# The first loads of a four-layer conditional residual kernel, issued by other engines in another order, and one PE stage moved ahead of another

**Profile.** How to read it: one execution, slowest core, us unless ns; L and a number is a source line. 1 busy time by engine, 2 the same in 40 slices (tenths; PEclk the granted TensorE clock), 3 DMA queues, 4 the chain that set the end, 5 groups by cost and what they waited for, 6 DMA issues and landing times.

```text
span 236.1 us, 3384 instructions
## 1 busy us (share of the span) xinstructions
PE 227.5 (96%) x1162; PEld 190.1 (81%) x1162; DVE 137.3 (58%) x224; ACT 112.3 (48%) x180; POOL 34.4 (15%) x30
## 2 busy tenths in 40 slices
PE   7699999999999999999999999999999999999994
PEld 7599798877888898687788888888878888888993
DVE  1449669698758829946867528842734471226222
ACT  2567864685647644236468533255455353222220
POOL 4224102102004440500000000100033421000000
PEclk9999999999999999999999999999999999999999
DMA  4786574446367642110140000000410000003202
GB/s 137 198 299 100 79 106 104 73 66 107 57 96 119 82 73 26 17 15 0 27 65 0 0 4 1 0 0 0 69 22 0 0 0 3 0 0 59 33 0 89
DMA packets 65042, 12.56 MB, mean 53 GB/s; under 512 B 60650, under 2 KB 64578, under 8 KB 65026
## 3 DMA queue, kind: packets, MB, share of 16 engines
q1 hardware_dynamic: 63298, 11.17, 26.2%
q10 hardware_dynamic: 1600, 1.18, 1.9%
q0 software_dynamic: 128, 0.01, 0.0%
HBM read 10.24 MB, written 2.10 MB: 52 GB/s over the span
## 4 chain that ended last, share of the span: by engine, by line
PE 70%; SPq 20%; issue 4%; DMA 3%; DVE 2%; ACT 1%
PE hid_ps L672 10%; PE hid_ps L674 10%; PE hid_ps L673 10%; PE acc L672 8%; PE acc L673 8%; PE acc L674 8%; SPq L580 5%; SPq L559 5%; SPq L528 3%; PE pairs L677 2%; PE acc L873 2%; PE acc L874 2%; PE acc L872 2%; DMA b_raw<-in_L_cond_b_dram 2%; SPq L508 1%
## 5 line engine op out<-in xcount | busy, mean ns | idle before, releaser
L1052 ACT ACTIVATE hid_hi<-hid_ps 128x512 fp32r<-128x512 f32 x32 | 19.1, 598 | 57.1 <-PE hid_ps L674 57.1
L1215 DVE SCALAR_TENSOR_TENSOR hid_lo<-hid_ps,hid_hi 128x512 fp32r<-128x512 f32 x32 | 21.9, 685 | 28.9 <-ACT hid_hi L1052 28.9
L1047 ACT ACTIVATE hid_hi<-hid_ps,bias 128x512 fp32r<-128x512 f32 x32 | 22.0, 688 | 32.1 <-PE hid_ps L674 31.9
L1073 DVE TENSOR_TENSOR hid_lo<-hid,hid_hi 128x512 fp32r<-128x512 f32 x32 | 22.6, 706 | 17.4 <-ACT hid L1050 17.2
L672 PE MATMUL hid_ps<-res_hi,wi_hi 128*128 128x512 f32 x64 | 25.5, 398 | 0.5 <-DVE hid_lo L1215 0.5
L672 PE MATMUL hid_ps<-res_hi,fc_hi 128*128 128x512 f32 x64 | 25.6, 400 | 0.4 <-DVE res_lo L1179 0.3
L672 PE MATMUL acc<-hid_hi,fc_hi 128*128 128x512 f32 x64 | 25.6, 401 | 0.0
L674 PE MATMUL hid_ps<-res_hi,wi_lo 128*128 128x512 f32 x64 | 25.4, 396 | 0.0
L673 PE MATMUL acc<-hid_lo,fc_hi 128*128 128x512 f32 x64 | 25.4, 396 | 0.0
L674 PE MATMUL hid_ps<-res_hi,fc_lo 128*128 128x512 f32 x64 | 25.4, 396 | 0.0
L673 PE MATMUL hid_ps<-res_lo,fc_hi 128*128 128x512 f32 x64 | 25.4, 396 | 0.0
(11 more groups left out here) (161 smaller groups left out, 448.6 us busy)
## 6 DMA issues: line engine op xcount, KB each, us to landing
out_dram<-out_tok SPq DMA_DIRECT2D x24, 64.0 KB, 2.0
raw<-in_L_cond_fc_w_dram SPq DMA_DIRECT2D x2, 512.0 KB, 5.4
raw<-in_L_cond_wi_dram SPq DMA_DIRECT2D x16, 64.0 KB, 2.3
raw<-in_L_cond_wo_dram SPq DMA_DIRECT2D x32, 32.0 KB, 2.0
x_tok<-in_x_dram SPq DMA_DIRECT2D x16, 64.0 KB, 2.3
x_tok<-in_x_dram ACTq DMA_DIRECT2D x1, 512.0 KB, 3.6
raw<-in_L_cond_weight_dram SPq DMA_DIRECT2D x2, 256.0 KB, 3.4
raw<-in_L_cond_fc_w_dram ACTq DMA_DIRECT2D x1, 512.0 KB, 4.2
```

Of the source, the lines that this page charges most:

```text
L1047: fn(dst, hid_ps[:, arg % 2], ACT.Gelu, bias=bias_fc1(j)).then_inc(hid_hi_s, 1)
L1052: fn(dst, hid_ps[:, arg % 2], ACT.Relu).then_inc(hid_hi_s, 1)
L1073: return v.tensor_tensor(lo, whole, hi.bitcast(F32), ALU.subtract)
L1215: v.scalar_tensor_tensor(out=hid_lo[:, s], in0=hid_ps[:, arg % 2], scalar=0.0, in1=hid_hi[:, s].bitcast(F32), op0=ALU.max, op1=ALU.subtrac ...
```

**Timings so far.**

| | us |
|---|---|
| median of 3 runs | 237.87 |
| lowest and highest | 236.86, 239.31 |
| the profiled execution's own time | 237.73 |
| its span in the profile | 236.1 |
| PE busy | 227.5 (96%) |
| VectorE busy | 137.3 (58%) |
| ScalarE busy | 112.3 (48%) |
| GpSimd busy | 34.4 (15%) |

**Task.**

```python
def L0(x, subj, W, b):                       # conditional linear
    return einsum('bnh,boh->bno', x, W[subj]) + b[subj][:, None, :]

def L1(x, lang, W1, b1, W2, b2, gamma, beta):  # conditional adapter, then layer norm
    h = relu(einsum('bsh,bha->bsa', x, W1[lang]) + b1[lang][:, None, :])
    y = x + einsum('bsa,bah->bsh', h, W2[lang]) + b2[lang][:, None, :]
    return layernorm(y) * gamma[lang][:, None, :] + beta[lang][:, None, :]

def L2(x, exp, fc1_w, fc1_b, fc2_w, fc2_b, experts_w, experts_b):   # MLP with an expert part
    h = gelu(x @ fc1_w.T + fc1_b)
    return concat([h @ fc2_w.T + fc2_b, einsum('bnh,bph->bnp', h, experts_w[exp]) + experts_b[exp]])

def L3(x, subj, wi, wo, lora...):            # MLP with common and expert LoRA terms
    ...
x = x + L0(x, i7, ...); x = x + L1(x, i8, ...); x = x + L2(x, i15, ...); x = x + L3(x, i7, ...)
```

**Modification.** ScalarE keeps only the load of x's first tile. SyncE issues w1's two loads right after the first weight, then the rows of b0, the adapter's w2, the first half of fc1, x's second tile, gamma, the first part of fc2, beta and the second half of fc1. GpSimd issues the rows of b1 and b2, ahead of the other bias rows that it already issued. b1 and b2 get semaphores of their own. In the plan, l1a of tile 0 comes ahead of b0 of batch 0. No matmul, activation or vector operation is added or left out.

```diff
-            ("w_hi", w0_), ("w_lo", w0_), ("b0", 0), ("l1a", 0), ("w_adapt", 0), ("b_fold", 0), ("h1", 0),
+            ("w_hi", w0_), ("w_lo", w0_), ("l1a", 0), ("b0", 0), ("w_adapt", 0), ("b_fold", 0), ("h1", 0),
...
         def b1_load(q, lang, b):
...
-                        b1[bass.ds(lang, 1)].unsqueeze(1).to_broadcast([1, 2, A])).then_inc(b0_loaded[b], 16)
+                        b1[bass.ds(lang, 1)].unsqueeze(1).to_broadcast([1, 2, A])).then_inc(b1_loaded[b], 16)
...
         def b2_loads(q, lang, b):
...
-            q.dma_start(row_raw[A:2 * A:BLOCK, 1, :], b2[bass.ds(lang, 1)].to_broadcast([2, D])).then_inc(rows_loaded[b], 16)
+            q.dma_start(row_raw[A:2 * A:BLOCK, 1, :], b2[bass.ds(lang, 1)].to_broadcast([2, D])).then_inc(b2_loaded[b], 16)
...
             load_piece(PIECE_NO[(0, "w0")])
+            sp.wait_ge(lang_loaded, 16)
+            lang = [sp.value_load(idx[0:1, B:B + 1], min_val=0, max_val=w1.shape[0] - 1)]
+            w1_loads(sp, lang[0], 0)
             sp.wait_ge(rows_zero, 1)
             b0_loads(sp, subj[0], 0)
-            sp.wait_ge(lang_loaded, 16)
-            lang = [sp.value_load(idx[0:1, B:B + 1], min_val=0, max_val=w1.shape[0] - 1)]
-            b1_load(sp, lang[0], 0)
             adapt_loads(sp, lang[0], 0)
-            b2_loads(sp, lang[0], 0)
+            load_piece(PIECE_NO[(0, "fc1_0")])
             load_x(1)
+            gamma_loads(sp, lang[0], 0)
             load_piece(PIECE_NO[(0, "fc2_0")])
-            gamma_loads(sp, lang[0], 0)
             beta_loads(sp, lang[0], 0)
             load_piece(PIECE_NO[(0, "fc1_1")])
...
                 if name == "b0":
-                    pe.wait_ge(b0_loaded[arg], 16 * 2)
+                    pe.wait_ge(b0_loaded[arg], 16)
+                    pe.wait_ge(b1_loaded[arg], 16)
...
             fn(table_warm[:], mhalf[:, 0:1], ACT.Gelu)
-            act.wait_ge(lang_loaded, 16)
-            lang = act.value_load(idx[0:1, B:B + 1], min_val=0, max_val=w1.shape[0] - 1)
-            w1_loads(act, lang, 0)
-
-            fc1_first = raw[:, SLOT[(0, "fc1_0")]].rearrange("p (c h) -> p c h", c=CHUNKS // 2)
-            act.dma_start(fc1_first, fc1_w[0:HALF, :].rearrange("(c p) h -> p c h", p=P)).then_inc(raw_loaded[SLOT[(0, "fc1_0")]], 16)
...
                             pattern=[[-1, P]], channel_multiplier=1).then_inc(ident_ready, 1)
+            pool.wait_ge(lang_loaded, 16)
+            lang = pool.value_load(idx[0:1, B:B + 1], min_val=0, max_val=w1.shape[0] - 1)
+            b1_load(pool, lang, 0)
+            pool.wait_ge(rows_zero, 1)
+            b2_loads(pool, lang, 0)
             pool.wait_ge(mhalf_ready, 1)
             shared_bias_loads(pool, rest_loaded[0], bias_raw[0], 9)
...
                 elif name == "w_adapt":
-                    pool.wait_ge(rows_loaded[arg], 16 * 2)
+                    pool.wait_ge(rows_loaded[arg], 16)
+                    pool.wait_ge(b2_loaded[arg], 16)
```

More of the change, by code:

```diff
@@ L261, in build @@
         bias_loaded = [sem(f"bias_loaded{b}") for b in range(B)]
-        b0_loaded = [sem(f"b0_loaded{b}") for b in range(B)]
+        b0_loaded, b1_loaded, b2_loaded = ([sem(f"b{n}_loaded{b}") for b in range(B)] for n in range(3))
         rest_loaded = [sem(f"rest_loaded{b}") for b in range(B)]
```

**Predicted.** It took PE's wait for b1's row in the first 12 us, then a nearly always busy PE, as the bound; 1.0 - 0.2 - 0.35, about 0.45 us, gave 237.4 us against 237.87, range 236.4 to 238.5.

**Outcome.** New time over old: 1.0088, so slower.

The changed kernel takes 239.87 us (median of 22 runs, 238.38 to 244.36), the kernel before 237.86 us on the same chip (22 runs, 236.86 to 239.31). The ratio is 1.0088, with a 95% interval of 1.0067 to 1.0109: 2.0 us slower. The prediction was 237.4 us, 0.2% faster.

What follows compares the result with a forecast made beforehand.

Steps and rivals of the forecast that it cites:

- l1a no longer waits for the bias turn, 1.0 us gained: First 12 us: l1a, ahead of the turn, could start at 8.95 instead of about 10.0 us, a gain of 1.0 us.
- w1 leaves SyncE later than ScalarE, 0.2 us lost: Front: w1 leaves at about 4.8 not 4.63 us, the fold starts at about 7.1 not 6.92, 0.2 us lost.
- The hop through ScalarE comes bare, 0.35 us lost: Between turn and b_fold: l1a no longer hides the 0.17 us hop and its semaphores, about 0.35 us lost.
- The sum, b_fold 0.45 us earlier: Front: 1.0 - 0.2 - 0.35, about 0.45 us earlier; b_fold starts at 11.2 and not 11.62 us.
- The shift reaches the first product of the second layer: Behind b_fold: l0, l1b and layer norm follow without slack for PE, so the shift of about 0.45 us should arrive.
- From there PE is busy, so what arrives there arrives at the end: From the second layer's first product on: PE is busy over 90% in nearly every slice; no separate size given.
- The strongest way to the other side, w1 late or GpSimd's issues in the way, 238.6 us: Front: w1 lands late, or GpSimd's two extra issues make l1b or the bias turn wait a microsecond: 238.6 us.
- Within 1%: Whole kernel: time within 1% of before, chance 0.93; faster by over 1% 0.04, slower by over 1% 0.03.

**Why the prediction was wrong.**

**The main cause.** The kernel is bound at about 108 us by the engine that issues its loads. SyncE issues without a break from 14 to 105 us; the 32 expert blocks (loads of 8 KB each) at the end of this row hold up a transpose of VectorE, and behind it PE. In the profiled execution the row came 0.8 us later (the blocks from 89.29 instead of 88.49 us), PE's wait there grew from 0.33 to 1.28 us, PE went on 0.75 us later, and its last product was 0.75 us later too. With those blocks issued ahead of 24 loads that have slack (LoRA loads, weights of the last layer's low-rank terms), the changed kernel took 237.66 us instead of 239.87, ratio 0.9995 to the kernel before. With four small loads added ahead of the blocks the kernel before took 241.43 us. That the changed kernel's row is later as a rule, and not only in that one execution, is concluded from these times: single executions of kernels with the same instructions on SyncE came to this point at 87.88, 88.49 and 89.08 us.

Part of the 2.0 us is TensorE's clock. Behind waits of 1.94 us (the four loads added) and 2.62 us (w1 and fc1 put back on ScalarE) the granted clock was at half for about 3 us, which costs 1.7 us. Of the changed kernel's 22 runs 8 had a mean clock of 0.993 or less and took over 241.5 us; the other 14 have a median of 239.20 us, 1.3 above the kernel before. Of 57 runs of the kernel before beside the experiments 6 had such a clock, and of the 20 with the blocks first none. That the longer wait brings on the loss in the changed kernel is likely but not shown: no execution of it that lost the clock was profiled, and with w1 and fc1 alone on SyncE 5 of 9 runs had such a clock where the profiled one had a wait of 0.26 us.

**The part of the change that is enough for such a loss** is the move of w1 and the first half of fc1 from ScalarE to SyncE: alone, in the kernel before, it gives 239.73 us, ratio 1.0084, against 1.0088 for the whole change. The equal size is in part chance, for with the move alone the front is late as well: the first product of the second layer starts at 24.75 us against 23.93 before and 23.80 in the changed kernel. l1a's new place alone gives 237.25 us, ratio 0.9976, and the rows of b1 and b2 on GpSimd alone 237.43 us, ratio 0.9998. The three together make 0.6%, not 0.9; the exchange of gamma's load with fc2's was not run alone.

**Step by step.**

- *l1a no longer waits for the bias turn, 1.0 us gained.* Right. l1a started at 8.44 instead of about 10.0 us; the further 0.5 us came from the next step.
- *w1 leaves SyncE later than ScalarE, 0.2 us lost.* Wrong in sign. SyncE took 0.8 us from the end of the weight's issue to w1's, not the 1.3 us it had needed between other loads; w1 left at 4.31 instead of 4.63 us and the fold started at 6.30 instead of 6.92.
- *The hop through ScalarE comes bare, 0.35 us lost.* Right: PE's idle time before b_fold was 0.35 us.
- *The sum, b_fold 0.45 us earlier.* Mis-sized: 11.62 became 10.59, 1.0 us. It also left out the turn itself, 0.2 us, which now stands between l1a and b_fold; the forecast's own times give 11.3 and not 11.2 us.
- *The shift reaches the first product of the second layer.* Wrong: of 1.0 us only 0.13 were left. The turn of the remaining bias rows waited 1.04 us, until 16.12, where it had run at 15.80 without a wait. Which of its loads came last the trace does not say; GpSimd's rows were issued from 6.36 to 8.74 us instead of 1.88 to 6.36, and SyncE's beta at 10.24, with 0.5 MB more ahead of it on its queue. The runs speak against GpSimd's: with b1's and b2's rows alone on GpSimd the turn did not wait, and with w1 and fc1 alone on SyncE, GpSimd's rows issued by 6.04 us, it waited 1.62 us.
- *From there PE is busy, so what arrives there arrives at the end.* This step failed. A PE that was busy 96% of the time still waited 0.33 us at about 108 us, and in the changed kernel 1.28 us, for the expert blocks at the end of SyncE's row; what had arrived early from the front only made it wait longer there. The chain of waits named SyncE's queue with 20% of the span, on lines of loads from 54 to 104 us, and I took nothing from it. A load issued in the first 12 us was priced by when it is wanted, not by what it does to the row of issues behind it.
- *The strongest way to the other side, w1 late or GpSimd's issues in the way, 238.6 us.* The bias turn did wait a microsecond, but neither road was the one named: w1 came early, and GpSimd's issues alone cost nothing. The front still ended 0.13 us ahead, so this wait is not where the 2.0 us are.
- *Within 1%.* It was, at 0.88%, but outside 236.4 to 238.5 us.

**Why the row is late stays open.** Seen in the changed kernel: the DMA engines moved 0.43 MB less between 5 and 10 us (101 against 187 GB/s), were full from 14 to 22 us (share 1.11 against 0.78), and SyncE needed 15.61 us for 24 LoRA loads of batch 0 there, against 14.67. That the one makes the other is not shown. With w1 and fc1 put back on ScalarE the engines moved 205 GB/s between 5 and 10 us, and yet the 24 loads took 16.65 us, one issue alone 3.78 us. With w1 and fc1 alone on SyncE the engines were as full (1.08), and the 24 loads took 14.76 us; there the row is late because SyncE comes to them 0.94 us later, behind three issues more. And one program varies: with four kernels that have the same instructions on SyncE to that point the 24 loads took 14.33 to 15.14 us. The times do not settle it either: with w1 and fc1 put back on ScalarE in the changed kernel the time was 241.13 us, and with fc1 alone 238.89; with both back and two filler loads, 237.29 to 242.79 us. So the move is enough to make such a loss, but undoing it in the changed kernel did not unmake it. Single issues of SyncE take 0.5 to 1.4 us longer than usual at other places too, differently in each kernel's trace. Also open are the last 0.6 us between the changed kernel and the kernel before when both have the blocks first (237.66 and 237.03 us).

**Issue as the limit.** The Trainium skill, on the page "DMA: Bandwidth & Descriptors", section "Issuing engines are not separate DMA queues", says that issuing from several engines saves only the time that the sequencer needs to initiate a DMA, usually small beside the DMA itself. Here it is not small: 32 blocks of 8 KB take 0.5 us each to issue one behind the other, 16.2 us in all, and 1.5 us from issue to landing, so their issue sets when the last one is there. The Trainium skill, on the page "Perfetto Trace Analysis", section "What 'DMA-bound' means", names this case, an issuing engine whose track is solid with DMA issues; the traces agree.

**What to carry to other kernels.**

Look along the issuing engine's queue for an unbroken row of issues, and find who waits for its last load: an issue that is added or held ahead of it can shift that wait, even 80 us later. Price a moved load by three things, when it is wanted, what it leaves the DMA engines to do in the meantime, and what it does to the issues behind it. The cure is order: the load that is waited for goes ahead of loads that have slack; here that took 2.2 us off the changed kernel (239.87 to 237.66 us).

**What the runs showed of the hardware.**

- A wait of PE costs more than its length once the clock falls: an idle time of 1.94 us was followed by about 3 us at a granted clock of 0.50, worth 1.7 us, and one of 2.62 us by the same; in the profiled executions an idle time of 1.28 us was not.
- While the DMA engines were full an issue on SyncE took up to 3.78 us instead of 0.56 (the LoRA load at 17.01 us of the changed kernel with w1 and fc1 put back, DMA share 1.09 from 17 to 21 us). Full engines alone do not foretell it: at a share of 1.08 the 24 LoRA loads took no longer than at 0.78.
- The row of issues is not the same each time: in the profiled executions of four kernels with the same instructions on SyncE to that point, the loads behind the LoRA loads began at 29.43, 29.53, 29.76 and 30.23 us. And the changed kernel spreads more: 238.38 to 244.36 us against 236.86 to 239.31.
